# One clear of a value tile moved from GpSimd to VectorE, and one normalisation moved up in VectorE's order

### What does this kernel compute?

```python
x = x + jnp.tanh(g_xattn[0]) * _L0_xattn_ref(_layernorm(x), ctx, ctx, w_q, b_q, w_k, b_k, w_v, b_v, w_o, b_o)

def _L0_xattn_ref(query, key, value, ...):        # 16 heads of 8 features, causal mask
    q = proj(query, w_q, b_q); k = proj(key, w_k, b_k); v = proj(value, w_v, b_v)
    scores = jnp.where(mask, jnp.einsum('bhqd,bhkd->bhqk', q, k) / np.sqrt(D_K), -jnp.inf)
    attn = jax.nn.softmax(scores, axis=-1)
    out = jnp.einsum('bhqk,bhkd->bhqd', attn, v).transpose(0, 2, 1, 3).reshape(B, S, D_MODEL)
    return out @ w_o.T + b_o

x = x + jnp.tanh(g_ffn[0]) * _L0_ffn_ref(_layernorm(x), ...)       # quantised feed-forward, 512 inner
x = x + jnp.tanh(g_xattn[1]) * _L1_xattn_ref(_layernorm(x), ...)   # strided cross-attention
x = x + jnp.tanh(g_ffn[1]) * _L1_ffn_ref(_layernorm(x), ...)       # 16 experts, top 2, and a shared one
```

### Which lines change?

The clear of the second half of `vz` leaves GpSimd's list, where it stood between `spread_values(0, 1, HALF, 2)` and `bias_into_x0(0)`, and becomes the second instruction of VectorE's list, under a semaphore of its own. In VectorE's list the statistics of the second half's input now stand ahead of `k_masked(0)`, and `normalize_half(1)` stands between the two maxima of sequence 0, after `split_max(0, 0)` and ahead of `top(0, 1)`, where it was behind `split_max(0, 1)`. Sizes and arithmetic stay as they were.

```diff
@@ -175,7 +175,7 @@
         e_h = rest1[:, 0:2, :]
 
 
-        names = """ld_x0 ld_x1 ld_c0 ld_c1 ld_a1 ld_a2 ld_f ld_l ld_s ld_e stored idle_ok ident_ok const_ok gates_ok v_ok vz_zero ob_zero ob_ok minus_ok wT_zero
+        names = """ld_x0 ld_x1 ld_c0 ld_c1 ld_a1 ld_a2 ld_f ld_l ld_s ld_e stored idle_ok ident_ok const_ok gates_ok v_ok vz_zero vz_late_zero ob_zero ob_ok minus_ok wT_zero
             ln_stats0 ln_stats1 ln_mv0 ln_mv1 ln_ve0 ln_ve1 ln_rstd0 ln_rstd1
             a_xn proj proj_out km_ok qm_ok
             gbo_ok gbo3_ok x_bo x_bo3 a_S a_mx a_hi a_mid a_mT a_mTs a_T a_exp a_PV a_rl a_on a_y a_res
@@ -304,7 +304,7 @@
             def spread_values(s, first, last, done):
 
                 pool.wait_ge(sm["ld_a2"], 16)
-                pool.wait_ge(sm["vz_zero"], s + 1)
+                pool.wait_ge(sm["vz_late_zero" if s else "vz_zero"], 1)
                 pool.wait_ge(sm["proj_out"], J_V[s] + 1)
                 n = last - first
                 for t in range(2):
@@ -344,7 +344,6 @@
             pool.wait_ge(sm["ln_rstd1"], 1)
             spread_values(0, 0, 1, 0)
             spread_values(0, 1, HALF, 2)
-            nc.gpsimd.memset(vz[:, HALF:B, :, :], 0.0).then_inc(sm["vz_zero"], 1)
             bias_into_x0(0)
             bias_into_x0(1)
             for v in range(HG):
@@ -676,6 +675,7 @@
         def _(dve):
             V = nc.vector
             V.memset(idle[:, :], 1.0).then_inc(sm["idle_ok"], 1)
+            V.memset(vz[:, HALF:B, :, :], 0.0).then_inc(sm["vz_late_zero"], 1)
 
             def aggregate(r, s):
 
@@ -723,8 +723,8 @@
 
             input_stats(0)
             normalize_half(0)
+            input_stats(1)
             k_masked(0)
-            input_stats(1)
             q_masked(0, 0)
             q_masked(0, 1)
 
@@ -822,6 +822,8 @@
                     layer_stats(n - 2, (n - 2) // HALF)
                 if n == 2:
                     weight_scales()
+                elif n == 0:
+                    normalize_half(1)
                 elif n == 5:
                     aggregate(1, 0)
                     weights_clipped(0)
@@ -831,9 +833,7 @@
                 split_max(n, 1)
                 if n:
                     heads_out(n - 1)
-                if n == 0:
-                    normalize_half(1)
-                elif n == 5:
+                if n == 5:
                     weights_clipped(1)
                 elif n == 6:
                     x_normalize(0)
```

### What did one profiled run look like?

How to read it: one execution, slowest core, us unless ns; L and a number is a source line. 1 busy time by engine, 2 the same in 40 slices (tenths; PEclk the granted TensorE clock), 3 DMA queues, 4 the chain that set the end, 5 groups by cost and what they waited for, 6 DMA issues and landing times.

```text
span 174.1 us, 5053 instructions
## 1 busy us (share of the span) xinstructions
PE 157.6 (91%) x2114; PEld 109.2 (63%) x2114; DVE 122.7 (71%) x353; ACT 79.8 (46%) x138; POOL 44.7 (26%) x63
## 2 busy tenths in 40 slices
PE   7878799999999989986788899999999989999993
PEld 5545568776666656664556677466676655667572
DVE  0589857757787979689797796759666685644453
ACT  1356575663654646773948641556122312221210
POOL 7825938977050000090041006100011000000000
PEclk9999999999999999999999999999999999999999
DMA  5987000000000000000000000000000000100001
GB/s 137 404 301 326 4 4 6 4 4 8 4 4 4 0 4 4 0 2 4 0 0 0 4 0 0 0 2 4 0 0 0 0 4 2 60 0 0 0 0 60
DMA packets 1894, 5.90 MB, mean 34 GB/s; under 512 B 208, under 2 KB 592, under 8 KB 1744
## 3 DMA queue, kind: packets, MB, share of 16 engines
q1 hardware_dynamic: 1152, 4.01, 6.4%
q10 hardware_dynamic: 720, 1.57, 2.6%
HBM read 5.06 MB, written 0.52 MB: 32 GB/s over the span
## 4 chain that ended last, share of the span: by engine, by line
PE 64%; DVE 17%; ACT 10%; issue 4%; DMA 2%; POOL 1%; DVEq 0%; ACTq 0%
PE banks L1436 10%; PE banks L1411 10%; PE banks L1414 10%; PE banks L1163 4%; DVE xn L692 3%; PE banks L1140 3%; DVE banks L770 2%; ACT pT L479 2%; PE banks L1424 2%; PE banks L1238 2%; DMA x_all<-in_x 2%; ACT ffn_work L555 2%; ACT f_hqT L561 2%; PE banks L1202 2%; PE banks L1051 2%
## 5 line engine op out<-in xcount | busy, mean ns | idle before, releaser
L1436 PEld LDWEIGHTS banks<-ews,rest 128*128 128x128 f32 x160 | 20.6, 191 | 7.8 <-issue 7.7
L770 DVE TENSOR_REDUCE banks<-banks 128x4 f32<-128x512 f32 (+1 forms) x32 | 17.4, 626 | 9.8 <-PE banks L1170 9.6
L1051 PE MATMUL banks<-idle 128*128 128x256 bf16 x158 | 22.1, 285 | 1.2 <-DVE idle L678 1.2
L655 ACT ACTIVATE full<-banks 128x512 f32<-128x512 f32 x20 | 11.9, 593 | 21.9 <-PE banks L1411 21.9
L280 POOL TENSOR_SCALAR ve<-mv 128x4 f32<-128x4 f32 x8 | 1.9, 238 | 74.9 <-DVE mv L684 74.9
L1436 PE MATMUL banks<-ews,rest 128*128 128x128 f32 x160 | 21.0, 275 | 0.0
L1411 PE MATMUL banks<-nT,ews 128*128 128x512 f32 x40 | 20.6, 597 | 0.0
L1009 DVE TENSOR_TENSOR xnT<-full,banks 128x512 f32<-128x512 f32 x20 | 13.7, 683 | 9.6 <-PE banks L1414 7.3
L1414 PE MATMUL banks<-nT,ews 128*128 128x512 f32 x40 | 20.4, 592 | 0.0
L1051 PEld LDWEIGHTS banks<-idle 128*128 128x128 bf16 x158 | 16.0, 102 | 4.8 <-DVE idle L678 1.2
L1021 DVE TENSOR_TENSOR rest<-xnT,banks 128x512 f32<-128x512 f32 x20 | 13.7, 687 | 5.2 <-PE banks L1424 4.6
(11 more groups left out here) (182 smaller groups left out, 320.1 us busy)
## 6 DMA issues: line engine op xcount, KB each, us to landing
ews<-in_ew SPq DMA_DIRECT2D x1, 1928.5 KB, 8.4
fws<-in_fw SPq DMA_DIRECT2D x1, 768.0 KB, 8.1
cT<-in_ctxT ACTq DMA_DIRECT2D x2, 256.0 KB, 5.5
x_all<-in_x SPq DMA_DIRECT2D x2, 256.0 KB, 4.8
lws<-in_lw ACTq DMA_DIRECT2D x1, 449.0 KB, 8.5
sels<-in_sel ACTq DMA_DIRECT2D x1, 320.0 KB, 8.8
a<-in_aw ACTq DMA_DIRECT2D x1, 256.0 KB, 5.1
out_x<-x_all SPq DMA_DIRECT2D x1, 256.0 KB, 2.0
```

The costliest lines, as they stand in the source:

```text
L655: nc.scalar.activation(e_sil[:, k % 2, :], bank[k % 2][:, :], ACT.Silu).then_inc(sm["e_silr"], 1)
L770: V.tensor_reduce(group_max(p)[:, u, :, :], scored[:, :, :, keys], AX.X, ALU.max).then_inc(sm["a_mx"], 1)
L1051: mm(bank[t][:, 0:2 * S], idle[:, 0:128], idle[:, :], start=True, stop=True)
L1436: last = mm(bank[t][:, b * D:(b + 1) * D], e_h[:, u, b * S:(b + 1) * S], expert(c)[2], start=(c == 0 and (b == 0 or s == 1 and b == 2)), s ...
```

### How long did it take before?

| | before |
|---|---|
| time, median of 3 runs | 176.9 us (176.38 to 177.18) |
| the profiled execution: its own time | 176.89 us |
| the profiled execution: its span, first to last instruction | 174.1 us |
| busy: TensorE matmul / VectorE / ScalarE / GpSimd | 157.6 / 122.7 / 79.8 / 44.7 us |
| chain of waits that ended last, by engine | TensorE 64%, VectorE 17%, ScalarE 10%, issue 4%, DMA 2%, GpSimd 1% |
| of it, the normalisation of the input (line 692) | 3% |
| granted TensorE clock | 1.000 |

### Faster or slower?

The edit saved 0.84% of the run time.

| | before | after |
|---|---|---|
| time, median | 176.99 us (176.15 to 177.52, 7 runs) | 175.18 us (174.94 to 176.33, 7 runs) |
| ratio | | 0.9916, 95% interval 0.9892 to 0.9941 |
| span of the profiled execution | 174.1 us | 173.1 us |
| wait of TensorE for the second half's normalisation | 1.00 us | none |
| busy: TensorE matmul / VectorE / ScalarE / GpSimd | 157.6 / 122.7 / 79.8 / 44.7 us | 157.0 / 122.9 / 79.8 / 42.1 us |

The kernel became faster by 0.84%, or 1.5 us by the ratio. Of this, 1.0 us is in the span, from the first to the last instruction; the rest lies outside it.

What follows compares the result with a forecast made beforehand. TensorE was taken to be held by the second half's normalisation, with a chain through TensorE behind it: -1.00 us (wait) + 0.2 (later maxima) + 0 (clear, masked keys) = -0.8 us, or 176.1 us, range 175.3 to 177.0.

Steps and rivals of the forecast that it cites:

- The main cause: Second half's normalisation, 4.79 us beside GpSimd's adds and clear, waits while GpSimd works on SBUF; TensorE idles 1.00 us for it.
- The wait goes in full: Before the second half's transposes: TensorE's whole 1.00 us idle time for the normalisation goes, -1.00 us.
- The normalisation's own place: Second half's normalisation starts near 14.46 in place of 15.80, two operations done before the adds at 14.97, end near 16.
- the second maxima: Moved back 1.2 us or a little more, to about 17.2 to 17.6; TensorE took them up at 17.29; charged 0.2 us.
- The clear on VectorE: In 3.62 us of VectorE's idle time: takes 3.24 us at most, ends by 4.4 before the input lands; cost 0.
- The feared holding of each other by the two clears: VectorE's clear and GpSimd's prologue hold each other up; first scores 1.5 to 2 us late, 177.8 us; chance of slower 0.11.
- The masked keys behind the statistics: VectorE's 0.50 us idle before the masked queries absorbs the move; they end before TensorE starts its scores; cost 0.
- The sum: Whole kernel: -1.00 us for the wait plus 0.2 for the maxima gives -0.8 us, or 176.1 us.

### Why was the prediction right on the cause and low on the size?

**The main cause.** GpSimd's 2.66 us clear held the last operation of the second half's normalisation, so that it ended at 20.59 us, and TensorE stood idle for 1.00 us before the transposes that read it. In the changed kernel that wait is gone and the span is 1.0 us shorter; this is the larger part of the 1.5 us. With the same clear split into four instructions in its old place, and nothing moved, the span also fell, from 174.1 to 173.0 us; with the clear doubled TensorE's wait grew to 3.56 us. So what counts is the length of the one GpSimd instruction that VectorE's operation runs into. The Trainium skill ("SBUF — State Buffer", "Who interferes with whom") says that of a VectorE operation in a 2-port mode and a GpSimd instruction, whichever issues first takes a shared pair of ports for the whole instruction, and the other blocks fully. These runs agree on the holding, one instruction at a time (2.79 us beside the 2.66 us clear). That it is a port, or which of the two issued first, is not something they show: the held operation's row starts at 17.80 us, ahead of the clear's at 17.86.

**The wait goes in full: right.** The prediction took 1.00 us off, and TensorE no longer waits for the normalisation. The masks behind the transposes came 0.91 us earlier, of which 0.04 us was there at the start, where the input landed earlier (VectorE's first statistics at 4.76 in place of 4.80), so that 0.87 us is left. The other 0.13 us went at a limit that the prediction didn't name: the exponential of the group before, which ends at 20.28 us and for which the masks now wait. Of it, 0.08 us is the price of the later maxima, told next. The lead was still 0.94 us near the end of the kernel, as forecast for a chain through TensorE.

**The normalisation's own place: end right, cost too high.** Between the two row maxima of the first sequence it was to end near 16 and ended at 15.91. The prediction charged 0.2 us for the second maxima, which it moved back by 1.2 us or a little more. They came back by 1.36 us, to 17.25, and the price was 0.08 us. Most of the move was free, because TensorE had to wait until 17.11 for an exponential, ahead of the next sequence's first masks; the rest delayed its list. Counted from the first statistics, the masks behind the transposes came 0.87 us earlier in the changed kernel and 0.86 with the order alone changed (the clear left on GpSimd, the statistics and the normalisation moved up). They came 0.95 us earlier with the clear alone moved to VectorE and 0.94 with the clear in four pieces on GpSimd, both with the normalisation in its old place. Each figure is from one execution.

**The clear on VectorE: right.** It was to take 3.24 us at most and to end by 4.4. It took 2.62, started 0.59 us after the end of VectorE's first instruction and ended at 4.39, before the input. That the end fits so closely is partly luck: the shorter time and the later start, neither of them forecast, cancel. The feared holding of each other by the two clears did not happen: VectorE's ran at 1.77 to 4.39 and GpSimd's at 2.63 to 5.29, with 2.66 us as before. The Trainium skill ("SBUF — State Buffer", "Who interferes with whom") says that a VectorE instruction with at most one SBUF input, outside the 2-port modes, does not contend with GpSimd. The trace agrees for this clear, which took 2.62 us beside GpSimd's; in which mode it ran is not shown.

**The masked keys behind the statistics: right.** They were to cost nothing. They ended at 11.54, and VectorE was idle for 0.53 us after them.

**The sum: too small.** Forecast was -0.8 us, 1.00 for the wait less 0.2 for the maxima. Inside the span that was close: of the 1.00 us, 0.08 went to the maxima and 0.05 more to the exponential, which leaves 0.87 us, and the profiled spans differ by 1.0. But the measured ratio 0.9916 gives -1.5 us. That is 175.4 us from the 176.9 us that the forecast started from, just inside the range of 175.3 to 177.0; the median of the seven runs, 175.18 us, is 0.1 below its low end. What the sum left at nothing, without naming it, is the time before the first or after the last instruction: it was 2.05 to 3.37 us in 22 runs of the kernel before (median 2.9) and 1.69 to 3.12 us in the 7 runs of the changed one (median 2.1). The span alone is worth 0.6%; the other 0.3% was not foreseen.

The part outside the span went with the clear on VectorE. With the clear alone moved its median was 2.1 us, for a ratio of 0.9912; with the clear left on GpSimd it was 2.9 with the order alone changed (ratio 0.9943), 3.1 with the clear in four (0.9955) and 3.2 with the clear doubled. It lay under 2.0 us in 6 of the 13 runs with the clear on VectorE and in none of the 47 others. By what way the clear would do this no trace shows, and the values of all the kernels overlap, so the cause of this part stays open.

**What the prediction missed.** It did not ask whether one half of the change is enough. Each by itself removes the whole wait: profiled spans were 173.4 us with the clear alone moved (173.1 to 173.5 over its runs, with an input that landed 0.4 us later in the profiled one) and 173.2 us with the order alone changed, against 173.1 us for both. The gains do not add, since there was one wait to remove, and behind it TensorE waits for the exponential and no longer for VectorE. With the clear moved, the earlier place of the normalisation only adds its 0.08 us.

### What carries over to other kernels?

When an operation of VectorE on float32 in SBUF takes several times its free length, look for a GpSimd instruction that ends just before it does: here 17.86 + 2.66 = 20.52 against 20.59. Such a hold lasts one instruction, so cutting a long GpSimd instruction into pieces, moving it, or moving VectorE's work out of its way are three ways to nearly the same gain (spans 173.0, 173.4 and 173.2 us against 174.1), of which one is enough. Here the first two were the cheaper, as moving VectorE's work delayed the maxima behind it by enough to cost 0.08 us. A hold costs only what the waiting engine then idles, and the gain stops at the next limit, here the exponential, about 0.1 us short of the whole wait.

### What did the runs show of the hardware that was not expected?

Whether VectorE is held depends on its operation: its 2.62 us clear and GpSimd's 2.66 us clear ran side by side, while one normalisation of 128x128 float32, 0.33 us when free, waited for a whole clear of GpSimd, 2.79 us with the wait and 5.35 us with the doubled one. It ended 0.07 and 0.08 us behind these clears, less than its free length, so the rows do not show at which point of the operation it was held.

An idle TensorE cost more than its idle time in one run: behind the 3.56 us wait the granted clock stood at 0.57 over 3.3 us and then at 0.50, the lower of the two levels (1.2 GHz). From the start of the transposes to the second masks behind them TensorE took 5.52 us (23.27 to 28.79) in place of 4.10 (20.65 to 24.75), 1.4 us more. Behind the 1.00 us wait of the kernel before, the clock stayed at 1.00.
